# Two graph layers and two mixture-of-experts layers: bias by the last feature, fp16 hi/lo second products, a planned order of beats

## Chip, cores, metric

One core of one Trainium2 chip. The metric is the device time of one execution, in microseconds (us); lower is better. Before: 1156.69 us, median of 3 runs (1154.6 to 1160.1).

## What is computed

Four stages over x (128 graphs x 64 nodes x 128 features), each added to x after a layer norm without weights:

```python
x = x + gat(layernorm(x), adj, W, a)          # softmax(leaky(s1_i + s2_j) + log(adj + 1e-6)) @ (h W)
x = x + ffn0(layernorm(x))                    # gelu(x W1s + b1s) W2s + b2s, for all tokens, plus
                                              # 2 of 8 experts: gelu(x W1p[e] + b1p[e]) W2p[e] + b2p[e] (128 -> 512 -> 128)
x = x + elu(gate * f_hom + (1 - gate) * f_het)  # graph layer: theta, W_h, W_t, b_t, and adj with degree norm
x = x + ffn1(layernorm(x))                    # 2 of 8 experts chosen by x Wg + bg (128 -> 256 -> 128)
```

## The kernel before

The 8192 tokens lie in 16 blocks of 512 (`C` = 4 column blocks of 128 tokens). Kind "A" is the work of one block in the first graph stage, kind "C" in the second. Work is laid out in beats of 10 slots: `SEQ` gives one block per beat (16 A, then 16 C), and tables (`PE_AT`, `ACT_AT`, `DVE_AT`, `POOL_AT`, `SP_AT`) say in which beat after its start, and in which slot, each piece of a block stands on each engine. `order` walks these tables, and every engine issues its instructions in that order, in its own queue; they meet by semaphores. There are 40 beats, with hand-written lists of beats for the routed work.

After its layer norm a block's rows are written as fp16 high and low parts (`xhl`). The router (`top_two`, `ranks`, `give_slots`) works on groups of 4 blocks. POOL scatters the rows of a group to DRAM (`xs`), sorted by expert, one indirect DMA for 128 rows (L580), 32 of them per group; SP brings back units of 512 rows (`xs_t`), transposed. A unit F is 4 column blocks, each with an expert of its own, whose number is loaded into registers of PE at run time (L1138). In layer 0 a unit has 4 steps (512 hidden features in fours), in layer 1 it has 2; there are 40 units in each layer. The shared expert has one unit S per block, of 4 steps.

A step is `up_product` (L1142 the bias, a product with `is_of` over 512 columns; L1149 to L1151 three fp16 products per column block: high x high, high x low, low x high), a Gelu on ACT from PSUM to `h32` in fp32 (L694; L691 for S), and `down_product` (L1189, or L1176 for S: one fp32 product per column block, seen as two records in the trace; in the first step of a unit also a bias product per column block, L1186 or L1174). Down products follow `LAG` = 2 steps behind. PSUM holds two banks for up products, two for down products, three for the graph parts, and one for small results.

ACT copies a unit's sum to `ysb` (L699), SP stores it to `ys`, and POOL gathers two rows per token back, again 128 rows at a time (L595), 8 for a block; DVE adds them to X (L819 in layer 0, L1038 and L1040 in layer 1), and SP stores the result. The power -1/2 of each layer norm is POOL's (L570), in the same queue as scatters and gathers. At the start SP loads inputs and weights, and fills the scatter targets `xs` with zeros (L465); DVE and ACT split the first weights into fp16 high and low parts. The second weights stay in fp32.

Of the kernel before, what the change touches and what calls it, by code (L numbers as in the profile page):

```python
# [5 lines left out]
F32 = mybir.dt.float32  # L6
F16 = mybir.dt.float16
# [6 lines left out]
P = 128  # L14
D = 128
# [12 lines left out]
LAG = 2  # L28
GROUPS = (4, 4, 4, 4)
SLOTS = 10  # L30

# [3 lines left out]
    "A": ({"xa_tr": 2, "scores": 4, "wh": 4}, {"p_tr": 0, "att": 2}, {"logits_0": 1}, {}),  # L35
    "C": ({}, {"adj_tr": 0, "f": 0, "gate": 1, "het": 3, "hom": 3}, {}, {"logits_1": 2}),
}
ACT_AT = {
    "A": ({"xt_a": 2, "wh_copy": 5, "exp_a": 7}, {"pt_copy": 1, "hi_f": 7}, {}, {}),
# [3 lines left out]
    "A": ({"stats_a": 0, "norm_a": 2, "soft_1": 5, "soft_2": 6, "deg": 7, "num": 8},  # L43
          {"attend": 3, "stats_f": 4, "norm_f": 6, "low_f": 8}, {"lg_0": 1}, {}),
    "C": ({"comb": 0, "stats_b": 1, "norm_b": 3, "low_b": 4}, {"f_scale": 2, "mix_1": 5, "mix_2": 6},
          {"elu": 1, "stats_g": 2, "norm_g": 5, "low_g": 6}, {"lg_1": 2}),
}
POOL_AT = {
    "A": ({"rstd_a": 1}, {"rstd_f": 5}, {}, {}),
# [3 lines left out]
    "A": ({"adj_next": 9}, {"tr_f": 8}, {}, {}),  # L53
    "C": ({"adj_bd": 0, "tr_b": 5}, {}, {"tr_g": 7}, {}),
}
ROUTE_AT = {"top": 4, "ranks": 7, "slots": 8, "w_tanh": 8}


def mk_adj_ffn_kernel(
# [19 lines left out]
    ROUTES = [(layer, g) for layer in range(2) for g in range(NG)]  # L79


    SEQ = [("A", b) for b in range(NB)] + [("C", b) for b in range(NB)]
    BEATS = len(SEQ) + 8
    units_in = [[] for _ in range(BEATS)]
    jobs_in = [[] for _ in range(BEATS)]
    outs_in = [[] for _ in range(BEATS)]
    route_in = [[] for _ in range(BEATS)]

    def spread(items, table, beats):
        for n, item in enumerate(items):  # L90
            table[beats[n * len(beats) // len(items)]].append(item)

    def routed(layer, g):
        return [("F", layer, g, n) for n in range(UNITS[g])]

    def scatters(layer, g):
        return [("scatter", layer, g, j, k) for j in range(COLS[g]) for k in range(2)]

    def gathers(layer, b):
        return [("gather", layer, b, c, k) for c in range(C) for k in range(2)]  # L100

    for b in range(NB):
        units_in[b + 2].append(("S", b))
    for g in range(NG):
        last = START[g] + GROUPS[g] - 1
        route_in[last + 2].append((0, g))
        route_in[NB + last + 3].append((1, g))
        spread(scatters(0, g), jobs_in, list(range(last + 3, last + 6)))
        spread(routed(0, g), units_in, list(range(last + 7, last + 11)))
    for b in range(NB):  # L110
        jobs_in[NB + b - 1].extend(gathers(0, b))
    spread(routed(1, 0), units_in, [26, 27, 28])
    spread(routed(1, 1), units_in, [29, 30, 31])
    spread(routed(1, 2), units_in, [33, 34, 35])
    spread(routed(1, 3), units_in, [37])
    spread(scatters(1, 0), jobs_in, [23, 24, 25])
    spread(scatters(1, 1), jobs_in, [27, 28])
    spread(scatters(1, 2), jobs_in, [31, 32])
    spread(scatters(1, 3), jobs_in, [35])
    for g, beats in enumerate(((29, 30, 31, 32), (33, 34, 36, 36), (36, 36, 36, 36), (38, 38, 38, 38))):  # L120
        for b in range(GROUPS[g]):
            jobs_in[beats[b]].extend(gathers(1, START[g] + b))
            outs_in[min(beats[b] + 1, BEATS - 1)].append(START[g] + b)

# [1155 lines left out]
```

## Time and profile before

| | before |
|---|---|
| median of 3 runs | 1156.69 us |
| profiled execution | 1157.85 us |
| its span | 1156.1 us |
| PE busy | 945.7 us (82%), granted clock 0.894 of 2.4 GHz |
| POOL busy | 588.4 us (51%) |
| DVE busy | 500.1 us (43%) |
| ACT busy | 413.5 us (36%) |
| chain that ended last | PE 61%, POOL 14%, DVE 10%, issue 7%, DMA 5% |

The page gives busy times of whole engines; which engine holds up the kernel differs by stage, so the stages are read one by one below. "PEldq" and "PEq" are PE's sequencer, which issues weight loads and products; its register operations are not counted as busy time.

### The profile page before, as it was taken

The numbers are of one execution on the slowest core, as the hardware profiler recorded it, in microseconds if no ns is written. First come the engines' busy times: TensorE is split into PE (matmuls) and PEld (weight loads), VectorE is DVE, ScalarE is ACT, GpSimd is POOL, SyncE is SP. The second block draws the span as 40 slices with busy tenths as digits, with TensorE's granted clock in tenths as the row PEclk, the third lists the DMA queues.
The fourth block names the chain that finished last, engine by engine and source line by source line (L and its number), as shares of the span: only waits on it lengthen the run. The fifth ranks groups of instructions, "written<-read, shape, count | busy, mean of one in ns | idle before, by whom it ended". The sixth has DMA issues, their size and how long they took to land.

```text
span 1156.1 us, 23443 instructions
## 1 busy us (share of the span) xinstructions
PE 945.7 (82%) x8032; PEld 731.3 (63%) x8032; DVE 500.1 (43%) x1885; ACT 413.5 (36%) x642; POOL 588.4 (51%) x611
## 2 busy tenths in 40 slices
PE   5586878999999999999999999799599707937920
PEld 4465656777777777777777777576477505725710
DVE  5777677343353432634446443274248331300101
ACT  2453353443444433444444443244144312312300
POOL 2112663423034643467633676447663776477755
PEclk9997888999999999999999999798589866977965
DMA  8623343223322235354434443365445324626642
GB/s 233 165 65 85 93 112 64 62 57 79 72 60 59 71 81 97 79 101 102 116 79 98 98 108 74 79 133 124 114 109 122 101 69 104 153 89 126 136 129 70
DMA packets 248751, 114.62 MB, mean 99 GB/s; under 512 B 163450, under 2 KB 239284, under 8 KB 248644
## 3 DMA queue, kind: packets, MB, share of 16 engines
q1 hardware_dynamic: 232260, 79.54, 31.2%
q0 software_dynamic: 16384, 33.59, 10.2%
q8 instruction: 75, 1.23, 0.4%
q14 instruction: 32, 0.26, 0.1%
HBM read 32.33 MB, written 47.19 MB: 69 GB/s over the span
## 4 chain that ended last, share of the span: by engine, by line
PE 61%; POOL 14%; DVE 10%; issue 7%; DMA 5%; SPq 3%; ACT 0%; POOLq 0%; ACTq 0%
PE ps_y L1189 19%; POOL xs L580 8%; PE ps_h L1149 6%; PE ps_h L1142 6%; POOL gy L595 5%; PE ps_y L1176 5%; PE ps_h L1151 4%; PE ps_h L1150 4%; PE ps_y L1186 3%; DMA xt_f<-xhl 3%; DMA xs_t<-xs 1%; PE ps_s L1246 1%; PE ps_s L1078 1%; PE ps_s L1224 1%; PE ps_s L1046 1%
## 5 line engine op out<-in xcount | busy, mean ns | idle before, releaser
L580 POOL DMA_INDIRECT xs<-xhl,slot_u x256 | 258.1, 1008 | 124.4 <-issue 73.4
L595 POOL DMA_INDIRECT gy<-ys,slot_u x256 | 247.5, 967 | 99.9 <-issue 73.7
L694 ACT ACTIVATE h<-ps_h 128x512 f32<-128x512 f32 x240 | 141.7, 597 | 422.4 <-PE ps_h L1151 420.4
L1189 PE MATMUL ps_y<-w2p,h 128*128 x1280 | 208.9, 292 | 0.0
L1189 PEld LDWEIGHTS ps_y<-w2p,h 128*128 128x128 f32 x1280 | 164.5, 191 | 12.4
L1142 PE MATMUL ps_h<-is_of,brow 40*128 40x512 f16 x240 | 96.6, 403 | 84.1 <-DMA xs_t<-xs 75.7
L1189 PE MATMUL ps_y<-w,h 128*128 x640 | 131.0, 322 | 0.0
L1149 PE MATMUL ps_h<-xs_t,w1p_h 128*128 128x128 f16 x640 | 117.2, 222 | 0.0
L1151 PE MATMUL ps_h<-xs_t,w1p_l 128*128 128x128 f16 x640 | 115.5, 219 | 0.0
L1150 PE MATMUL ps_h<-xs_t,w1p_h 128*128 128x128 f16 x640 | 115.5, 219 | 0.0
L1189 PEld LDWEIGHTS ps_y<-w,h 128*128 128x128 f32 x640 | 93.6, 205 | 11.5
L1142 PEld LDWEIGHTS ps_h<-is_of,brow 40*128 40x128 f16 x240 | 22.4, 93 | 113.0 <-issue 88.3
L1176 PE MATMUL ps_y<-w2s,h 128*128 128x128 f32 x512 | 89.1, 306 | 0.0
L1149 PEld LDWEIGHTS ps_h<-xs_t,w1p_h 128*128 x640 | 62.3, 97 | 36.6 <-issue 36.6
L1176 PEld LDWEIGHTS ps_y<-w2s,h 128*128 128x128 f32 x512 | 75.2, 208 | 10.7 <-issue 2.2
L570 POOL TENSOR_TENSOR rs_f<-var_f,neg_half 128x4 f32<-128x4 f32 x16 | 16.8, 1049 | 117.2 <-DVE var_f L748 117.2
L1186 PE MATMUL ps_y<-brow,is_of 40*128 40x128 f16 x320 | 73.7, 230 | 0.3 <-ACT h L694 0.3
L1038 DVE TENSOR_TENSOR X<-X,gy 128x512 f32<-128x512 f32 x16 | 11.1, 694 | 133.3 <-DMA gy<-ys,slot_u 133.3
L1149 PE MATMUL ps_h<-xs_t,w_h 128*128 128x128 f16 x320 | 67.2, 240 | 0.0
L1151 PE MATMUL ps_h<-xs_t,w_l 128*128 128x128 f16 x320 | 67.1, 240 | 0.0
L1150 PE MATMUL ps_h<-xs_t,w_h 128*128 128x128 f16 x320 | 67.1, 239 | 0.0
L691 ACT ACTIVATE h<-ps_h,cols 128x512 f32<-128x512 f32 x64 | 43.9, 686 | 56.9 <-PE ps_h L1125 55.6
(197 smaller groups left out, 1745.6 us busy)
## 6 DMA issues: line engine op xcount, KB each, us to landing
ys<-ysb SPq DMA_DIRECT2D x80, 256.0 KB
xs<-adj_b SPq DMA_DIRECT2D x2, 2560.0 KB, 16.2
X<-in_x SPq DMA_DIRECT2D x16, 256.0 KB, 3.3
xs<-xhl,slot_u POOLq DMA_INDIRECT x256
gy<-ys,slot_u POOLq DMA_INDIRECT x256
result<-X SPq DMA_DIRECT2D x16, 256.0 KB
adj_a<-in_adj SPq DMA_DIRECT2D x16, 128.0 KB, 3.0
gy<-in_L_ffn_W1p SPq DMA_DIRECT2D x8, 256.0 KB, 4.0
```

The lines of the kernel that those rows point to most:

```text
L570: pool.tensor_tensor(ln.rs[:], ln.var[:], neg_half[:, 0:C], ALU.pow).then_inc(ln.rstd, 1)
L580: pool.indirect_dma_start(xs_d[r % 2], bass.IndirectOffsetOnAxis(ap=slot_u[:, r, k, j:j + 1], axis=0), xhl[:, r % 2, j, :], None).then_inc ...
L595: pool.indirect_dma_start(gy[:, n % 2, k, c, :], None, ys_d[layer, GROUP_OF[b]], bass.IndirectOffsetOnAxis(ap=slot_u[:, r, k, c0 + c:c0 + ...
L691: act.activation(h32[b % 4][:], ps_h[b % 2][:], ACT.Gelu, bias=cols[:, k:k + 1], scale=1.0 / WSCALE).then_inc(gelu, 1)
L694: act.activation(h32[b % 4][:], ps_h[b % 2][:], ACT.Gelu, scale=1.0 / WSCALE).then_inc(gelu, 1)
L1142: pe.matmul(h[:], brow[:, B1[layer] + k * P:B1[layer] + (k + 1) * P], chosen, start=True, stop=False, skip_group_check=True)
L1149: pe.matmul(h[:, t], wh, xs[:, 0, t], start=False, stop=False, skip_group_check=True)
L1150: pe.matmul(h[:, t], wh, xs[:, 1, t], start=False, stop=False, skip_group_check=True)
L1151: ins = pe.matmul(h[:, t], wl, xs[:, 0, t], start=False, stop=i == TPU - 1, skip_group_check=True)
L1176: ins = pe.matmul(o, h32[q % 4][:, c * P:(c + 1) * P], w2s[:, k, :], start=False, stop=last, skip_group_check=True)
L1186: pe.matmul(o, is_of[0:BR, r, 1, tile:tile + 1].to_broadcast([BR, P]), brow[:, B2[layer]:B2[layer] + D], start=c == 0, stop=False, skip_gr ...
L1189: ins = pe.matmul(o, h32[q % 4][:, c * P:(c + 1) * P], w, start=False, stop=last, skip_group_check=True)
```

## The change

1. The bias of every first product is carried by the last feature. A normalised row sums to zero over its features, so the last weight row is subtracted from the others, the last row of the weights is replaced by the bias, and the last feature of `xn` is held at 1 (`normalised` writes 127 columns). L1142 goes, with the bias products of the gate and the bias of the Gelu in S. The subtraction is DVE's (`weight_sub`), on 13 pieces of first weights, each with three transfers in place of one.
2. The second products are fp16 high/low, as the first are. ACT runs the Gelu twice (fp32 `h32`, fp16 `hhi`), DVE forms `hlo`, and `down_product` has three products per column block. The second weights are split too; the weights are now 26 pieces, prepared three per beat.
3. The parts of A are spread over four beats in place of two (three), and their slots are moved. The small PSUM bank goes; small results share a graph bank, and up products have three banks. `LAG` is 3. The groups are 3, 4, 5 and 4 blocks.
4. The scores of A take a full product with `wa1_rep` (128 x 128 per column block) in place of one column.
5. `plan` sets the beats: at most 10 steps (8 routed beside a shared unit's 4) and 16 jobs of POOL per beat, A blocks first, `xhl` as 10 places for blocks of either layer, three scatter targets in place of two.

```diff
-LAG = 2
-GROUPS = (4, 4, 4, 4)
+LAG = 3
+GROUPS = (3, 4, 5, 4)
+STEPS_IN_BEAT = 10
+JOBS_IN_BEAT = 16
+PIECES_IN_BEAT = 3
+PLACES = 10
+XS = 3
...
+            gathers("E", 1, todo_e, 2)
+
+            steps = 0
+            if shared and part0.get(("A", shared[0]), t) + 4 <= t:
+                units_in[t].append(("S", shared.pop(0)))
+                steps += SH
+            for l, g in ROUTES:
+                while ffn[l, g] and not scatters[l, g] and scattered_at[l, g] < t and steps < STEPS_IN_BEAT:
+                    units_in[t].append(ffn[l, g].pop(0))
+                    steps += (K0, K1)[l]
...
+                i = FIRSTS.index(n)
+                last, landed = last_rows(n), last_in[i % LASTS]
...
+                    sp.dma_start(stage[0:D - 1, at], src[0:D - 1].rearrange("d (k p) -> d k p", p=P)).then_inc(done, 16)
+                    sp.dma_start(stage[D - 1:D, at], bias.rearrange("(u k p) -> u k p", u=1, p=P)).then_inc(done, 16)
+                    sp.dma_start(last[0:D - 1, at], src[D - 1:D].rearrange("u (k p) -> u k p", p=P)
+                                 .to_broadcast([D - 1, k, P])).then_inc(landed, 16)
...
-                for k in range(2):
+                for k in range(XS):
                     sp.dma_start(xs_d[k].rearrange("(p a) d -> p a d", p=P),
...
                     act.wait_ge(up, b + 1)
+                    need(act, h_low, b - 1)
+                    act.activation(h32[b % 2][:], ps_h[b % 3][:], ACT.Gelu, scale=1.0 / WSCALE)
                     need(act, down, b - 3)
...
+                    act.activation(hhi[b % 4][:], ps_h[b % 3][:], ACT.Gelu, scale=1.0 / WSCALE).then_inc(gelu, 1)
...
+                if name == "low":
+                    dve.wait_ge(gelu, b + 1)
+                    need(dve, down, b - 3)
+                    dve.tensor_tensor(hlo[b % 4][:], h32[b % 2][:], hhi[b % 4][:], ALU.subtract).then_inc(h_low, 1)
...
-                pe.matmul(h[:], brow[:, B1[layer] + k * P:B1[layer] + (k + 1) * P], chosen, start=True, stop=False,
-                          skip_group_check=True)
...
-                pe.wait_ge(gelu, q + 1)
+                pe.wait_ge(h_low, q + 1)
...
+                for c in range(C):
+                    o = y[:, c * D:(c + 1) * D]
+                    t = slice(c * P, (c + 1) * P)
+                    if u[0] == "S":
+                        wh, wl = w2s_h[:, k, :], w2s_l[:, k, :]
+                    else:
+                        e = experts[n][c * P // T]
+                        wh = w2_h[u[1]][:, bass.ds(e, 1), k, :].rearrange("p e d -> p (e d)")
+                        wl = w2_l[u[1]][:, bass.ds(e, 1), k, :].rearrange("p e d -> p (e d)")
+                    pe.matmul(o, hhi[q % 4][:, t], wh, start=False, stop=False, skip_group_check=True)
+                    pe.matmul(o, hlo[q % 4][:, t], wh, start=False, stop=False, skip_group_check=True)
+                    ins = pe.matmul(o, hhi[q % 4][:, t], wl, start=False, stop=last, skip_group_check=True)
```

## Rows read from the trace of the kernel before

**Rows 1.** Busy us (count) by stage: PE, PEld, DVE, ACT, POOL; clock, DMA share, GB/s.

```profile
0.00:205.00 205.00, 148.51 (x940) 113.37 (x941) 143.97 (x576) 82.70 (x121) 69.38 (x91) 0.90 0.44 115
205.00:733.00 528.00, 513.11 (x4750) 405.07 (x4747) 224.70 (x865) 219.03 (x345) 250.07 (x246) 0.98 0.38 84
733.00:1000.00 267.00, 204.57 (x1705) 154.38 (x1705) 113.06 (x413) 86.71 (x134) 161.68 (x162) 0.79 0.47 109
1000.00:1156.00 156.00, 79.48 (x644) 58.48 (x643) 18.37 (x32) 25.07 (x42) 107.23 (x112) 0.76 0.46 112
```

**Rows 2.** Timeline of POOL in the tail: start us, us, instruction, idle before it.

```profile
1001.14 1.00 POOL L580 DMA_INDIRECT xs<-xhl,slot_u  x1 [12.19 <-DVE slot_u L943]
...
1041.96 0.98 POOL L595 DMA_INDIRECT gy<-ys,slot_u  x1 [0.30 <-issue]
...
1109.25 0.94 POOL L595 DMA_INDIRECT gy<-ys,slot_u  x1 [7.36 <-DMA ys<-ysb]
1110.50 0.94 POOL L595 DMA_INDIRECT gy<-ys,slot_u  x1 [0.31 <-issue]
```

**Rows 3.** Timeline of PE, one routed step of layer 0.

```profile
501.94 0.22 PE L1151 MATMUL ps_h<-xs_t,w1p_l 128*128 128x128 f16 x1
501.99 1.11 PE L1189 MATMUL ps_y<-w2p,h 128*128 x8
503.03 0.39 PE L1142 MATMUL ps_h<-is_of,brow 40*128 40x512 f16 x1
503.35 0.23 PE L1149 MATMUL ps_h<-xs_t,w1p_h 128*128 128x128 f16 x1
```

**Rows 4.** Timeline of PE, down products in a unit's first step.

```profile
508.21 0.23 PE L1186 MATMUL ps_y<-brow,is_of 40*128 40x128 f16 x1
...
508.79 0.23 PE L1186 MATMUL ps_y<-brow,is_of 40*128 40x128 f16 x1
```

**Rows 5.** Chain of work that ended last, "hom" of two blocks, two beats apart.

```profile
523.59 1.81 PE ps_s L1246 x8
...
584.52 1.81 PE ps_s L1246 x8
```

**Rows 6.** Timeline of PE, part of a shared step.

```profile
140.24 0.38 PE L1125 MATMUL ps_h<-xt_f,w1s_h 128*128 128x512 f16 x1
140.46 1.05 PE L1176 MATMUL ps_y<-w2s,h 128*128 128x128 f32 x8
141.35 1.02 PE L1205 MATMUL ps_s<-xt_a,wa_rep 128*128 128x512 f32 x2
```

**Rows 7.** Lines 1149, 1189, 1138 on PE's sequencer: count, ns, first and last start.

```profile
L1149 PEldq FUSED_REGOPS  x4: 46/48/51, 804.5 to 805.2; - x4
...
L1189 PEldq FUSED_REGOPS  x4: 37/40/42, 805.6 to 806.0; - x4
...
L1138 PEldq TENSOR_LOAD <-texp_i x80: 327/332/802, 200.0 to 1095.4; - x80
```

**Rows 8.** Timeline of PE where the array had run dry, third and fourth column block.

```profile
786.58 0.23 PE L1149 MATMUL ps_h<-xs_t,w_h 128*128 128x128 f16 x1
...
786.82 0.23 PE L1149 MATMUL ps_h<-xs_t,w_h 128*128 128x128 f16 x1
```

**Rows 9.** Timeline of ACT, two Gelus in a row.

```profile
803.49 1.06 ACT L694 ACTIVATE h<-ps_h 128x512 f32<-128x512 f32 x2
```

**Rows 10.** Timeline of DVE, the low part of a block's rows.

```profile
945.20 0.68 DVE L759 TENSOR_TENSOR xhl<-xn_g,xhl 128x512 f16<-128x512 f32 x1
```

**Rows 11.** Timeline of POOL at the same time.

```profile
945.96 1.37 POOL L580 DMA_INDIRECT xs<-xhl,slot_u  x1 [0.30 <-issue]
```

**Rows 12.** Timeline of SP's queue during the zero fill.

```profile
13.51 9.59 SPq L465 DMA_DIRECT2D xs<-adj_b  x2
23.15 8.49 SPq L471 DMA_DIRECT2D gcn_f<-in_L_gnn_theta  x1
```

**Rows 13.** Timeline of DVE, start of beat 8.

```profile
131.17 0.87 DVE L742 BATCH_NORM_STATS2 st_a<-X 128x6 f32<-128x128 f32 x4
```

More of the change, by code:

```diff
@@ L78, in mk_adj_ffn_kernel @@
     TILES_MAX = max(TILES)
[L79 to L123, printed above, removed]
+    EPP = C // K1
@@ L125, in mk_adj_ffn_kernel @@
+    PLACE = {}
+    BEATS = plan()
+    prep_in = [list(range(t * PIECES_IN_BEAT, min((t + 1) * PIECES_IN_BEAT, PIECES))) for t in range(BEATS)]
     units = [u for t in range(BEATS) for u in units_in[t]]
@@ L143, in stream @@
             yield q, ("up", q)
+            if q and q - 1 not in flush_after:
+                yield q, ("low", q - 1)
+            if q in flush_after:
+                yield q, ("low", q)
             waiting.append(q)
@@ L169, in order @@
             items, jobs = slots_of_beat(t)
+            for b in outs_in[t]:
+                yield "store", b
             for s in range(SLOTS):
                 for part in (3, 2, 1, 0):
-                    if 0 <= t - part < len(SEQ):
+                    if 0 <= t - part and SEQ[t - part]:
                         kind, b = SEQ[t - part]
@@ L243, in mk_adj_ffn_kernel @@
         xs_t = [sb(f"xs_t{k}", [P, 2, UNIT], F16) for k in range(4)]
-        h32 = [sb(f"h32_{k}", [P, BLK]) for k in range(4)]
+        h32 = [sb(f"h32_{k}", [P, BLK]) for k in range(2)]
+        hhi = [sb(f"hhi_{k}", [P, BLK], F16) for k in range(4)]
+        hlo = [sb(f"hlo_{k}", [P, BLK], F16) for k in range(4)]
         ysb = sb("ysb", [P, 3, BLK])
@@ L385, in route_no @@
         def route_no(layer, g):
-            return layer * NG + g
+            return ROUTES.index((layer, g))
         def place(layer, b):
@@ L393, in xhl_of, with rows_gone @@
         def xhl_of(layer, b):
-            r, c0 = place(layer, b)
-            return xhl[:, r % 2, c0:c0 + C, :]
-        def scatter_total(r):
-            return sum(16 * 2 * COLS[ROUTES[i][1]] for i in range(r % 2, r + 1, 2))
+            return xhl[:, PLACE["AC"[layer], b][0]]
+        def rows_gone(eng, layer, b):
+            was = PLACE["AC"[layer], b][1]
+            if was:
+                g = GROUP_OF[was[1]]
+                eng.wait_ge(scattered[route_no("AC".index(was[0]), g)], 16 * 2 * COLS[g])
         def last_step(layer, g):
@@ L405, in f_no, with halves, last_rows @@
             return KIND_NO[UNIT_NO["F", layer, g, n]]
-        def stage(n):
-            return gy[:, (n % 4) // 2, n % 2]
+        def halves(n):
+            w, kind, e = PIECE[n]
+            if kind == "s":
+                return (w1s_h[:], w1s_l[:]) if w == 1 else (w2s_h[:], w2s_l[:])
+            both_h, both_l = (w1_h, w1_l) if w == 1 else (w2_h, w2_l)
+            if kind == "p":
+                return both_h[0][:, e], both_l[0][:, e]
+            return tuple(r[1][:, e:e + EPP].rearrange("p e k f -> p (e k) f") for r in (both_h, both_l))
+        def last_rows(n):
+            return ysb[:, FIRSTS.index(n) % LASTS].rearrange("p (c d) -> p c d", c=C)
         block = ctx.enter_context(nc.Block())
@@ L451, in setup @@
[L451 to L456 removed]
+                for t in range(2):
+                    for n in prep_in[t]:
+                        weight_piece(n)
@@ L889, in first_of_equal @@
                                       ALU.is_equal).then_inc(r_top, 1)
-                logits = lg[:, r % 2, 0:n, :]
+                logits = lg[:, layer, 0:n, :]
                 last = START[g] + GROUPS[g] - 1
```

576 lines of the change are left out of this document (315 added, 261 removed).

## The prediction, made before the changed kernel was run

> **What bounds the kernel now.** I read the busy times by stage first [rows 1]. DVE sums to 500 us over the four stages and ACT to 414 of 1156, so neither is the bound. Until 205 us only attention blocks and shared experts run, and PE is busy for 149 of 205; from 205 to 733 PE is busy for 513 of 528 us, at a mean granted clock of 0.98 (nearly always the 2.4 GHz level); from 733 to 1000 PE has 205 of 267 and POOL 162; from 1000 on PE has 79 of 156. So the middle 528 us are PE's and the rest is not. The end is POOL's: the last 32 scatters start at 1001.1 and the first gather behind them at 1042.0, so 1.28 us each; gathers follow every 1.25 us, with one wait of 7.4 us for the last expert outputs [rows 2].
>
> What PE's middle is made of: a routed step (one quarter of a unit in layer 0, one half in layer 1) takes 2.04 us. The four fp32 second products, in 8 records, and the turn back to fp16 take 1.04 us (501.99 to 503.03), the bias product over 512 columns 0.32 us, then twelve fp16 products go at 0.056 us each, 0.67 us in all [rows 3]. In the first step of a unit's second product each of the four column blocks also has a bias product in fp16: a block then takes 0.58 us and not 0.26 [rows 4], so 4 x 0.32 = 1.28 us per unit. Layer-0 units: 4 x 2.04 + 1.28 = 9.44 us; layer-1 units: 2 x 2.04 + 1.28 = 5.36 us; with 40 of each, 592 us. A check: from one block's "hom" to that of two blocks later is 60.9 us [rows 5], and these two beats hold 20 steps and 5 units, 47.2 us; the other 13.7 are graph parts, logits and one stall, near 6 to 7 us per block.
>
> **PE after the change, counted for the array.** The bias products over 512 columns go, 240 of them; a second product is twelve fp16 products (0.67 us) in place of 1.04; the bias of the second product now stands between fp16 neighbours, 0.056 us. A step is 24 x 0.056 = 1.34 us, a layer-0 unit 5.6, a layer-1 unit 2.9: 340 us in place of 592. A shared step goes from 3 x 0.22 + 0.89 [rows 6] to 3 x 0.22 + 0.67 us.
>
> **PE after the change, counted for issuing.** This is the term I trust most against the first count. Each product on a weight of an expert found at run time needs a register operation on PE's sequencer. In one restart after a stall the four such operations of L1149 start between 804.5 and 805.2 us, and those of L1189 between 805.6 and 806.0 [rows 7]: about 0.24 us for a column block with three products, 0.12 us for one with a single fp32 product. Where the array had run dry, the third and fourth column blocks start 0.24 us apart, though three products need 0.17 us [rows 8]. Before, this is hidden: 4 x 0.24 + 4 x 0.12 = 1.4 us of issuing per 2.04 us of array. After, the down product has the form of the up product (three products and two addresses per block), so a step needs 8 x 0.24 = 1.93 us of issuing against 1.34 of array. Per unit the load of the expert numbers (0.33 us [rows 7]) with its waits and the bias products add some 0.75 us (my estimate from its 0.33 and two waits): 8.5 us per layer-0 unit and 4.6 per layer-1 unit, 524 us in all. So routed work gains 68 us, not 252. Bounds for a step: 1.34 us (issuing is hidden) and 2.04 us (nothing gained). I take 1.93, as both [rows 7] and [rows 8] show the same 0.24.
>
> **What the other engines get.** ACT runs Gelu twice per step: two in a row take 1.06 us [rows 9], so +0.53 x 304 = 161 us. DVE gets one subtraction per step, 512 columns fp32 to fp16, 0.68 us by the nearest row [rows 10]: +207 us. Thirteen more pieces of weights to split and thirteen subtractions of the last row add some 18 us to DVE and 8 to ACT. ACT goes to about 585 and DVE to about 720 us of a span near 1060. In the middle stage DVE's 225 us [rows 1] become about 395 of 490 (208 steps x 0.68, and some 30 for two more blocks and the routes): not the bound, but every down product now stands behind a DVE instruction that is queued behind the graph's work (the waits for gathers and for POOL's power among it), where before only ACT lay between. Cover: three banks and four hhi/hlo buffers, two to three steps, some 5 us.
> POOL has the same 512 jobs. One of its jobs took 1.37 us, not the 0.98 of [rows 2], right behind DVE's subtraction of two SBUF tiles [rows 10, 11]. [...] Where POOL binds (the last two stages, 46 steps before the last scatters) I take 46 x 0.2 to 0.4 us, 9 to 18 us, as an upper bound and 5 us in the sum.
>
> **The front.** SP's queue is held up by the zero fill of the scatter targets: two fills of 2.56 MB block it from 13.5 us for 9.6 us, and the next transfer for 8.5 more [rows 12]. The change fills three of 3.1 MB, so 18.1 x 9.4/5.2 = 33 us, and puts 16 transfers for weights ahead of them (some 0.5 us of SP each). SP comes free near 55 us, and the pieces that beat 2 splits on DVE land near 63. DVE's in-order queue waits for them. Beats 2 to 7 then take 18 to 21 us each (before: beat 8 starts at 131 us [rows 13], 16.4 us per beat; more DVE work per beat now), so beat 8 starts at about 182 us, 51 later than before. In return the first routed unit comes two beats earlier.
>
> **The sum.** The plan in the diff, worked through, gives 45 beats; the last route is ready in beat 35. Beats 8 to 26 hold 160 routed steps, 12 shared units and 18 blocks. Issuing and array without any overlap: 40 x 8.5 + 12 x 5.5 + 18 x 6 = 514 us; if the queue hides all of the static work, 400. I take 490, since in each beat the two alternate ten times and the queue is short. Beats 27 to 35: 46 routed steps, 136 jobs of POOL at 1.29 us; four beats with ten steps at 27 us (10 x 1.93 + 5 x 0.75 + 4), five bound by POOL's 16 jobs and two powers, 22 us: 218 us. The tail: 32 x 1.28 + 96 x 1.25 + 8 = 169 us (before 155 from 1001.1 on [rows 2]: two more blocks are gathered behind the last scatters, and the 7.4 us wait goes). 182 + 490 + 218 + 169 = 1059 us of span. The profiled execution took 1157.9 us with a span of 1156.1, and the median of the runs is 1156.7, so span and median are within 1 us: 1060 us.
>
> **Rivals.**
> 1. Issuing does not bind (the addresses are reused, or queued far ahead). Then the middle is bound by DVE at about 395 to 425 us, and the time is 990 to 1000. Against it: [rows 8]. Chance 0.13.
> 2. The other side: the array's clock. When the sequencer leaves gaps of a third in every step, the granted clock may fall to 1.2 GHz. Rows: in the stage that never lets PE rest it is 0.98, in those with gaps 0.79 and 0.76 [rows 1]. At 1.2 GHz a step needs twice 1.34 = 2.68 us, 0.75 more than issuing, 180 us over 240 steps: 1240 us. It decides for "slower" once some 0.57 of the routed steps run low (0.57 x 180 = 103 us). [...] Chance 0.12, time near 1180 (two thirds low).
> 3. Lockstep: DVE's late subtraction holds PE and ACT in each beat, 3 us for each of 28 beats. For it: DVE's share of the middle goes from 43% to 80%, in one queue with the graph; against it: the depth of two to three steps. 1060 + 84 = 1145. Chance 0.14.
> 4. The change doesn't do what it says for the time: the routed stage is bound elsewhere and the front's 50 us and the longer tail eat the rest, 1155. Chance 0.04.
> My forecast has 0.57, with 1010 to 1105 as its own range.
>
> **How the numbers follow.** Range 1000 to 1165: it leaves out most of rival 1 and of rival 2, near 0.2 in all. A measurement of this kernel can tell about 0.5% (6 us) from no change. Faster: 0.57 + 0.13 + 0.12 of rival 3 = 0.82 with a little of rival 2 left out; same: 0.05; slower: 0.13, nearly all rival 2.
>
> **What would show it.** In the profile after: L1142's bias group gone and twelve fp16 products of the down group in 0.96 us and not 0.67, with "issue" ahead of the weight loads; a routed step of 1.9 to 2.0 us; granted clock above 0.85 in the middle; DVE's subtraction at 304 x 0.68; SP blocked for some 30 us before 60 us; the last scatters starting near 890 us and a tail of 169 us. Steps of 1.4 us prove rival 1, a clock near 0.5 rival 2, PE waiting on the subtraction rival 3.

## The result, and the profile after

The changed kernel takes 1321.2 us (1319.7 to 1322.3) where the kernel before took 1158.4 on the same chip: a ratio of 1.140, 95% interval 1.1375 to 1.143. I had predicted 1060 us, 1000 to 1165, and faster with a chance of 0.82. The profiled execution took 1319.65 us, with a span of 1317.9. The page of the kernel after, its busy slices first (a digit is 33 us), then the two POOL groups and two groups of the new work:

```profile
PE   0102000362259899989789978967734842858300
DVE  1102000783377987788778786777755941513211
DMA  1005501321243246223345626635734644658332
L683 POOL DMA_INDIRECT xs<-xhl,slot_u x256 | 284.7, 1112 | 96.4 <-issue 75.3
L698 POOL DMA_INDIRECT gy<-ys,slot_u x256 | 263.8, 1030 | 125.5 <-issue 71.7
L1124 DVE TENSOR_TENSOR hlo<-h,hhi 128x512 f16<-128x512 f32 x304 | 208.9, 691 | 190.1 <-ACT hhi L789 182.5
L789 ACT ACTIVATE hhi<-ps_h 128x512 f16<-128x512 f32 x304 | 182.3, 600 | 0.0
```

For the first 230 us (seven digits) no engine has more than two tenths of a slice, and the DMA engines are busy only in the fourth and fifth digit (the zero fill, L569). The subtraction is 304 x 0.691 us as predicted (0.68), a Gelu 0.60.

The same stages as in the sum of the prediction (up to the start of beat 8, beats 8 to 26, 27 to 35, tail), in the windows of the kernel after:

```profile
core 0: us, PE busy (x) PEld busy (x) DVE busy (x) ACT busy (x) POOL busy (x), PEclk, DMA share, GB/s
0.00:393.00 393.00, 79.91 (x549) 59.81 (x550) 119.78 (x415) 61.24 (x105) 51.84 (x75) 0.66 0.25 69
393.00:904.00 511.00, 449.04 (x5848) 380.80 (x5847) 403.36 (x1262) 340.84 (x597) 304.27 (x265) 0.95 0.44 94
904.00:1132.00 228.00, 125.05 (x1604) 109.11 (x1605) 131.89 (x432) 97.70 (x165) 159.20 (x150) 0.76 0.52 112
1132.00:1318.00 186.00, 76.61 (x944) 61.12 (x943) 45.36 (x72) 47.89 (x89) 127.21 (x128) 0.74 0.50 115
```

| stage | predicted | after | difference |
|---|---|---|---|
| to beat 8 | 182 | 393 | +211 |
| beats 8 to 26 | 490 | 511 | +21 |
| beats 27 to 35 | 218 | 228 | +10 |
| tail | 169 | 186 | +17 |
| sum | 1059 | 1318 | +259 |

The bounds of the stages are the first statistics of a block (DVE, tile st_a or st_b) that opens beats 0, 8 and 27, and the last route's slots on DVE. The front answers to [rows 12, 13]: its DMA share is 0.25 while it lasts nearly four tenths of a millisecond, so something serial may stand in it. SP's queue in the front, from the timeline (start, duration of the issue, DMA, count):

```profile
9.63 0.36 SPq L537 DMA_DIRECT2D gy<-in_L_ffn_W1s  x1
10.04 3.80 SPq L538 DMA_DIRECT2D gy<-in_L_ffn_b1s  x1
...
35.16 9.80 SPq L537 DMA_DIRECT2D gy<-in_L_ffn_W1p  x1
45.00 10.19 SPq L538 DMA_DIRECT2D gy<-in_L_ffn_b1p  x1
55.24 0.44 SPq L539 DMA_DIRECT2D ysb<-in_L_ffn_W1p  x1
...
97.10 9.89 SPq L506 DMA_DIRECT2D X<-in_x  x1
```

The 1 KB rows of layer 1's matrices take half of that each (the same view, later):

```profile
290.42 5.34 SPq L538 DMA_DIRECT2D gy<-in_L_ffn_b  x1
```

L537 loads 127 rows of 2 KB of a weight matrix, L538 one row (its bias), L539 broadcasts the matrix's last row over 127 partitions. Each pair holds SP for some 20 us, even where the transfer that is issued has one row (10.19 us for L538 at 45.00): it waits behind the 127-row transfers issued before it. The load of a block of X at 97.10 stands behind them all. While it does, the DMA engines have a share of one sixteenth and move 25 GB/s (a window of the same stretch):

```profile
35.00:45.00 10.00, 0.00 (x0) 0.00 (x0) 0.00 (x0) 0.00 (x0) 0.00 (x0) 1.00 0.07 25
```

And the in-order queue of DVE waits for each of them (its waits, us in total, times, longest):

```profile
DVE het_b L803 <- DMA ysb<-in_L_ffn_W1p: 60.1, 1, 60.1
DVE gy L803 <- DMA ysb<-in_L_ffn_W: 48.5, 3, 21.1
DVE gy L803 <- DMA ysb<-in_L_ffn_W1p: 40.2, 3, 20.6
```

In the middle the routed step looks as predicted. Two steps of the kernel after, the first product of each column block (answers to [rows 3] and [rows 8]):

```profile
837.99 0.22 PE L1274 MATMUL ps_y<-w2p_h,hhi 128*128 x1
...
838.25 0.21 PE L1274 MATMUL ps_y<-w2p_h,hhi 128*128 x1
...
838.48 0.22 PE L1274 MATMUL ps_y<-w2p_h,hhi 128*128 x1
...
838.71 0.22 PE L1274 MATMUL ps_y<-w2p_h,hhi 128*128 x1
...
838.94 0.23 PE L1235 MATMUL ps_h<-xs_t,w1p_h 128*128 128x128 f16 x1
...
840.86 0.23 PE L1235 MATMUL ps_h<-xs_t,w1p_h 128*128 128x128 f16 x1
```

Each column block starts 0.23 to 0.28 us after the one before, in the down product (L1274) as in the up product (L1235, at 838.94, 839.22, 839.46 and 839.69), though its three products follow 0.06 us apart. A step takes 838.94 to 840.86, 1.92 us; I had predicted 1.93.

### The profile page after: what moved, and what is told of

It is laid out like the page before. It is cut to its first block, busy times and chain, and to the rows that moved or that the text cites. A ratio compares the mean times of both kernels' runs of the same rounds, so it can differ in the third digit from the quotient of the medians.

```text
span 1317.9 us, 27222 instructions
## 1 busy us (share of the span) xinstructions
PE 730.6 (55%) x8942; PEld 610.9 (46%) x8942; DVE 700.4 (53%) x2177; ACT 547.7 (42%) x955; POOL 642.5 (49%) x616
## 3 DMA queue, kind: packets, MB, share of 16 engines
q8 instruction: 86, 1.41, 0.5%
## 4 chain that ended last, share of the span: by engine, by line
PE 29%; SPq 22%; POOL 18%; DVE 11%; issue 9%; DMA 5%; ACT 5%; POOLq 0%; ACTq 0%; DVEq 0%
POOL xs L683 9%; SPq L538 8%; POOL gy L698 7%; SPq L537 6%; PE ps_h L1235 5%; PE ps_y L1274 4%; PE ps_y L1276 3%; PE ps_h L1237 3%; PE ps_y L1275 3%; PE ps_h L1236 3%; DMA xs_t<-xs 2%; DVE hlo L1124 2%; ACT hhi L789 2%; DMA ysb<-in_L_ffn_W1p 2%; SPq L569 2%
## 5 line engine op out<-in xcount | busy, mean ns | idle before, releaser
L683 POOL DMA_INDIRECT xs<-xhl,slot_u x256 | 284.7, 1112 | 96.4 <-issue 75.3
L698 POOL DMA_INDIRECT gy<-ys,slot_u x256 | 263.8, 1030 | 125.5 <-issue 71.7
L1124 DVE TENSOR_TENSOR hlo<-h,hhi 128x512 f16<-128x512 f32 x304 | 208.9, 691 | 190.1 <-ACT hhi L789 182.5
L787 ACT ACTIVATE h<-ps_h 128x512 f32<-128x512 f32 x304 | 182.5, 600 | 260.9 <-PE ps_h L1237 179.9
L789 ACT ACTIVATE hhi<-ps_h 128x512 f16<-128x512 f32 x304 | 182.3, 600 | 0.0
L1235 PE MATMUL ps_h<-xs_t,w1p_h 128*128 128x128 f16 x640 | 135.6, 229 | 18.4 <-DMA xs_t<-xs 9.1
L1236 PE MATMUL ps_h<-xs_t,w1p_h 128*128 128x128 f16 x640 | 133.2, 225 | 0.0
L1237 PE MATMUL ps_h<-xs_t,w1p_l 128*128 128x128 f16 x640 | 132.9, 225 | 0.0
L1274 PE MATMUL ps_y<-w2p_h,hhi 128*128 x640 | 129.3, 222 | 2.3 <-DVE hlo L1124 2.1
L1275 PE MATMUL ps_y<-w2p_h,hlo 128*128 x640 | 129.0, 221 | 0.0
L1276 PE MATMUL ps_y<-w2p_l,hhi 128*128 x640 | 128.7, 221 | 0.0
L1235 PE MATMUL ps_h<-xs_t,w_h 128*128 128x128 f16 x320 | 74.9, 241 | 82.1 <-DMA xs_t<-xs 68.3
L1235 PEld LDWEIGHTS ps_h<-xs_t,w1p_h 128*128 x640 | 63.7, 100 | 39.6 <-issue 22.3
L1235 PEld LDWEIGHTS ps_h<-xs_t,w_h 128*128 x320 | 33.5, 105 | 96.4 <-issue 86.6
L1237 PE MATMUL ps_h<-xs_t,w_l 128*128 128x128 f16 x320 | 73.0, 236 | 0.0
L1274 PEld LDWEIGHTS ps_y<-w2p_h,hhi 128*128 128x128 f16 x640 | 62.9, 98 | 17.3 <-issue 3.6
```

The source lines that it names most:

```text
L683: pool.indirect_dma_start(xs_d[r % XS], bass.IndirectOffsetOnAxis(ap=slot_u[:, r, k, j:j + 1], axis=0), xhl_of(layer, START[g] + j // C)[: ...
L698: pool.indirect_dma_start(gy[:, n % 2, k, c, :], None, ys_d[layer, GROUP_OF[b]], bass.IndirectOffsetOnAxis(ap=slot_u[:, r, k, c0 + c:c0 + ...
L787: act.activation(h32[b % 2][:], ps_h[b % 3][:], ACT.Gelu, scale=1.0 / WSCALE)
L789: act.activation(hhi[b % 4][:], ps_h[b % 3][:], ACT.Gelu, scale=1.0 / WSCALE).then_inc(gelu, 1)
L1124: dve.tensor_tensor(hlo[b % 4][:], h32[b % 2][:], hhi[b % 4][:], ALU.subtract).then_inc(h_low, 1)
L1235: pe.matmul(h[:, t], wh, xs[:, 0, t], start=True, stop=False)
```

## The experiments

All times are medians; "split" is the base of most runs. They ran on several chips, where the kernel before took 1157.0 to 1161.5 us, so between runs the ratios to it are compared, and a difference of a few us is not told apart. The stages of the changed kernel and its variants are in one table behind the last.

**A transfer of 127 rows by itself.** The kernel before with loads of one weight matrix (rows of 2 KB) behind its last store, one at a time, two of each row count.

```diff
             sp.wait_ge(stored, 16 * NB)
+            for rows_n in (128, 127, 126, 124, 120, 112, 96, 64, 15, 1):
+                for _ in range(2):
+                    sp.dma_start(w2s[0:rows_n], W1s[0:rows_n].rearrange("d (k p) -> d k p", p=P)).then_inc(probe, 16)
+                    n_probe += 1
+                    sp.wait_ge(probe, 16 * n_probe)
```

> The kernel before, with 20 loads of the shared first weights added behind its end, one at a time: 128, 127, 126, 124, 120, 112, 96, 64, 15 and 1 rows of 2 KB, each twice. It measures the disputed cost alone. Theory: 128, 112, 96 and 64 rows (multiples of 16) land in 2 to 4 us; 127 rows need 127 x 0.084 = 10.7 us and some 2 us of latency, 126, 124 and 120 nearly as much, 15 rows 3 us. Rival (the source or the broadcast is slow, not the row count): all sizes land in 2 to 4 us.

Windows around one load each of 128, 127, 126, 124 and 112 rows (the last columns are granted clock, DMA share and GB/s):

```profile
1156.70:1158.30 1.60, 0.00 (x0) 0.00 (x0) 0.00 (x0) 0.00 (x0) 0.00 (x0) 0.50 0.69 164
1162.10:1173.60 11.50, 0.00 (x0) 0.00 (x0) 0.00 (x0) 0.00 (x0) 0.00 (x0) 0.50 0.06 23
1187.00:1188.60 1.60, 0.00 (x0) 0.00 (x0) 0.00 (x0) 0.00 (x0) 0.00 (x0) 0.50 0.59 161
1192.40:1196.00 3.60, 0.00 (x0) 0.00 (x0) 0.00 (x0) 0.00 (x0) 0.00 (x0) 0.50 0.25 71
1207.90:1209.10 1.20, 0.00 (x0) 0.00 (x0) 0.00 (x0) 0.00 (x0) 0.00 (x0) 0.50 0.69 191
```

By the packets of the trace, from the first packet's start to the last one's end: 128 rows 1.48 and 1.36 us, 127 rows 11.36 and 11.04, 126 rows 1.47 and 1.41, 124 rows 3.54 and 3.60, 120 rows 1.28 and 1.26, 112 rows 1.18 and 1.26, 15 rows 0.48 and 0.44. In the two 127-row loads 123 and 125 of the 127 packets of 2 KB take 84 ns, one after another. The share of 0.06 is one engine of sixteen; 124 rows have 0.25, four of sixteen. Beside its rows each load has small packets of 4 bytes, and their number is 16 for 128 rows, 1 for 127, 14 for 126, 4 for 124, 15 for 120, 16 for 112, 96 and 64, 15 for 15, and 1 for 1 row. In each of these ten row counts that number is the largest up to 16 that divides it, and the DMA share goes with it where it can be told: 0.06 with 1, 0.25 with 4, 0.69 with 16. Other row counts were not run. From a load's last packet to the next load's first 1.15 to 1.72 us pass, where I had some 2. My own theory was right for 127 rows and wrong for 126, 124 and 120, which I had expected to take nearly as long.

**The cure in the changed kernel ("split").** Each 127-row transfer of a weight matrix becomes two, of 112 and 15 rows.

```diff
-                    sp.dma_start(stage[0:D - 1, at], src[0:D - 1].rearrange("d (k p) -> d k p", p=P)).then_inc(done, 16)
+                    for rs in (slice(0, 112), slice(112, D - 1)):
+                        sp.dma_start(stage[rs, at], src[rs].rearrange("d (k p) -> d k p", p=P)).then_inc(done, 16)
```

(and the same for the broadcast of the last row)

> The changed kernel, each transfer of 127 rows (weights and the broadcast last row) cut into one of 112 and one of 15 rows. Theory: a transfer of 127 rows goes through one DMA engine, one 2 KB packet after another at 84 ns, 10.7 us each, and SP's queue stands behind them; 112 rows spread over 16 engines. Then beat 8 starts near 190 to 210 us and not 393, and the time is 1115 to 1150 us, below the kernel before. Rival (the number of bytes, the three zero fills, or the longer issue list in SP's queue hold the front): with more transfers it stays above 1290 us.

Measured: 1126.2 us, ratio to the kernel before 0.969 (0.967 to 0.971). 195 us of the 1321 go, and with them the sign of the result. Beat 8 starts at 198 us and not at 393; the other three stages stay within 2 us. Of the serial time (18 transfers of 2 KB rows at 10.7 us, 16 of 1 KB rows at 5.3, 278 us in all) some 83 had lain beside other work. SP's queue after the cure:

```profile
9.52 0.98 SPq L538 DMA_DIRECT2D gy<-in_L_ffn_W1s  x2
...
24.51 21.01 SPq L572 DMA_DIRECT2D xs<-adj_b  x3
45.57 10.88 SPq L576 DMA_DIRECT2D xt_g<-in_L_gnn_theta  x1
...
72.45 2.95 SPq L578 DMA_DIRECT2D xt_g<-in_L_gnn_b_t  x1
75.45 0.79 SPq L538 DMA_DIRECT2D het_b<-in_L_ffn_W1p  x2
```

The weights now take 0.8 to 1.0 us for two. What is left is the zero fill (L572, 21 us) and, behind it, the GCN matrices, which the change also loads as 127 rows and one (L576 to L578); the weights of beat 2 are issued at 75.5 us, where I had them landing at 63, and DVE waits for them:

```profile
DVE het_b L806 <- DMA ysb<-in_L_ffn_W1p: 41.9, 1, 41.9
```

**One part of the change in the kernel before ("before_127").** Nothing but 127 rows and one row in place of 128, in its loads of first weights.

```diff
-                    sp.dma_start(stage(n), W1p[n - 1].rearrange("d (k p) -> d k p", p=P)).then_inc(stage_in[n % 4], 16)
+                    for r0, r1 in ((0, 127), (127, 128)):
+                        sp.dma_start(stage(n)[r0:r1], W1p[n - 1][r0:r1].rearrange("d (k p) -> d k p", p=P))\
+                          .then_inc(stage_in[n % 4], 16)
```

(and the same for W1s and W1)

> The kernel before, with each of its transfers of first weights (9 of them 128 rows of 2 KB, and 8 of 128 rows of 1 KB) cut into 127 rows and 1 row, as the change has it; nothing else. One part of the change alone. A transfer of 127 rows took 11.3 us where one of 128 took 1.4. Theory (the row count alone makes the time): five are queued in the setup, so 40 us and more are lost in the first beats, and up to 10 us in each of the next, where nothing hides them: 1200 to 1240 us in place of 1158. Rival (the cost in the changed kernel was from its many transfers together with the zero fill, and the single ones lie beside other work): within 10 us of 1158.

Measured: 1200.7 us against 1157.0, ratio 1.0385 (1.035 to 1.042), +43.6 us. Beat 3 starts at 97 us and not at 54, 43 us later, and beat 8 at 193 and not at 150: the whole loss lies there. Four of the loads are in the setup (not five, as I had expected), and SP comes out of the setup at 68 us and not at 34. The next load is issued at 69.0 us, and with a transpose behind it makes up the rest before beat 3. The loads of the later beats are hidden: beat 8 is as late as beat 3. (4 x 10.7 us comes to the same 43 us, but the trace divides it into 34 and 9.) So the same loads cost nothing when they come one per beat behind other transfers, and nearly their whole time at the start of an in-order queue.

**The rest of the front ("gcn_cut", "late_fill").** First the gate's and the GCN's 127-row transfers cut too; then also the zero fills moved from the setup behind the weights of beats 0 to 2.

```diff
                 for n, src in ((THETA, theta), (WH, W_h), (WT, W_t)):
-                    sp.dma_start(gcn_f[0:D - 1, n], src[0:D - 1]).then_inc(layer1_in, 16)
-                    sp.dma_start(gcn_n[0:D - 1, n], src[D - 1:D].to_broadcast([D - 1, D])).then_inc(layer1_in, 16)
+                    for r0, r1 in ((0, 112), (112, D - 1)):
+                        sp.dma_start(gcn_f[r0:r1, n], src[r0:r1]).then_inc(layer1_in, 16)
+                        sp.dma_start(gcn_n[r0:r1, n], src[D - 1:D].to_broadcast([r1 - r0, D])).then_inc(layer1_in, 16)
```

> The kernel with its 127-row weight transfers cut at row 112 (1126 us), with the 127-row transfers of the gate and of layer 1's three GCN matrices cut in the same way. In the run before, those of the GCN matrices held SP from 45.6 to 75.4 us (seven issues, 2.95 to 10.9 us each) and DVE waited 41.9 us for the next weights. Theory (a transfer over 127 rows runs on one DMA engine, and SP is held behind it): thirteen issues of some 0.4 us in place of seven of 3 us, the weights of beat 2 are issued near 57 us, and all later marks move by 16 to 20 us: 1106 to 1110 us. Rival (it is the zero fill's traffic that holds SP until near 75 us, whatever is queued behind it): 1122 to 1126 us.

Measured: 1115.4 us, ratio 0.963 (0.959 to 0.967). Beat 3 starts at 86 us and not at 99, beat 8 at 184 and not at 198: 13 and 14 us where I had expected 16 to 20, and the time fell by 11. The direction is the theory's, the size a miss: some of the 30 us was the fill's traffic, which stands in front of whatever is queued behind it.

```diff
                 if name == "w_load":
                     weight_piece(b)
+                    if (b + 1) % PIECES_IN_BEAT == 0 and (b + 1) // PIECES_IN_BEAT - 3 < XS:
+                        fill((b + 1) // PIECES_IN_BEAT - 3)
```

> The same as the run with the GCN transfers cut, with the three zero fills of the scatter targets (21 us of SP in one piece in the run before) moved behind the weight transfers of beats 0, 1 and 2, one behind each, with a semaphore each; the first is needed by a scatter only in beat 6. Theory (the front is bound by SP's queue alone): DVE's wait for the weights of beat 2 falls below 5 us, beats 0 to 7 take 17 to 19 us each, beat 8 starts near 165 us and not at 198, and the time is 1085 to 1100 us, below both kernels. Rival (the fills hold each later beat's adjacency and transposes by 7 us each, as they held the weights): 1105 to 1115 us, no better than the run before.

Measured: 1085.2 us (1084.0 to 1089.1), ratio 0.938 (0.933 to 0.942), faster than both kernels. Beats 3 and 8 start at 54 and 157 us. SP is held as before, but in three pieces, and it is the adjacency of a later block that stands behind each:

```profile
29.57 0.79 SPq L539 DMA_DIRECT2D het_b<-in_L_ffn_W1p  x2
...
35.99 0.69 SPq L583 DMA_DIRECT2D xs<-adj_b  x1
36.80 9.49 SPq L513 DMA_DIRECT2D adj_a<-in_adj  x1
...
51.67 11.12 SPq L513 DMA_DIRECT2D adj_a<-in_adj  x1
...
69.97 7.70 SPq L513 DMA_DIRECT2D adj_a<-in_adj  x1
```

DVE's longest wait for weights is now 2.5 us. The three later stages are 513, 229 and 185 us, as in split: the front passes through to the end in full, and nothing of it is given back. A later fill was not tried in the kernel before, whose own two fills hold SP for 18 us [rows 12]; so the 6% against that kernel are not all the change's.

**What a routed step costs ("static", "no_third", "no_second").** Static addresses in place of those of the experts found at run time; then the down product without its third product, or without its second.

```diff
-                    _, experts[n] = nc.values_load_multi_w_load_instructions(
...
+                    experts[n] = [(m * TPU + i) % E for i in range(TPU)]
...
-                        wh = w2_h[u[1]][:, bass.ds(e, 1), k, :].rearrange("p e d -> p (e d)")
+                        wh = w2_h[u[1]][:, e:e + 1, k, :].rearrange("p e d -> p (e d)")
```

(and so for the other three weight operands)

> As split, but the expert of each tile is fixed when the kernel is built (tile number mod 8), not loaded from the routing, so rows go through wrong experts. It takes all register operations (16 per routed step) and the 80 loads of expert numbers off PE's sequencer and leaves the array's work as it is. Issuing theory: a routed step goes from 1.93 to about 1.35 us where nothing else binds, and the time falls by 40 to 120 us against split. Rival (ACT's two Gelus, DVE's subtraction and the graph's waits set the pace): it falls by under 20 us.

> As split, but each second product leaves out its third term (high part of the hidden values times low part of the weights), so part of the second product is not computed. It takes 4 array products of 0.056 us and 4 address operations with their issue (0.45 us) from each routed step. If the routed step is bound by issuing (1.93 us), it falls to about 1.5 us and the time by 40 to 100 us against split; if it is bound by the array, by at most 4 x 0.056 x 304 = 68 us, and by the same in shared steps; if ACT, DVE or waits between engines bind, by under 20 us.

> The kernel with cut weight transfers (1126 us), without the product of the low half of the activations with the high half of the weights (the results lose that term); the Gelu and subtraction that make the low half stay, and so do both expert addresses of each column block. It takes the same 0.22 us of array time per step as the run that left out the third product (1104 us), but none of the issuing. Theory (a routed step is bound by issuing, 0.24 us per column block): within 5 us of 1126. Rival (the array's time counts, as the queue in front of it hides the issuing): 1100 to 1108 us, like that run.

Measured: static 1103.9 us (0.950, 0.948 to 0.952), no_third 1104.4 (0.951, 0.949 to 0.953), no_second 1118.8 (0.967, 0.964 to 0.971), against 1126.2 for split (0.969, 0.967 to 0.971). By the ratios no_second is not told apart from split, as the issuing theory had it. Static and no_third gain 22 us, near the rivals' "under 20" and far from the 40 us and more of the theory.

The register operations that static takes away stand on PE's sequencer ("PEldq"). In the kernel before these are, at three lines of 960 column blocks each:

```profile
L1149 PEldq FUSED_REGOPS  x960: 46/46/51, 200.6 to 1099.1; - x192
L1151 PEldq ALU_OP  x960: 32/32/42, 200.8 to 1099.6; - x192
L1189 PEldq FUSED_REGOPS  x960: 37/37/42, 208.4 to 1102.8; - x192
```

L1150, on the weights of L1149, has none: three products have two operations, not one each as the words of the prediction have it (its sum counts two). The changed kernel has 960 each at L1235, L1237, L1274 and L1276, and static none at its four lines. The busy times of PE and PEld leave them out: the load of the expert numbers at 1048.0 us takes 0.33 us, and in the window over it neither is busy at all (the first two of the busy times):

```profile
L1138 PEldq TENSOR_LOAD <-texp_i x1: 333/333/333, 1048.0 to 1048.0; - x1
1048.00:1048.30 0.30, 0.00 (x0) 0.00 (x0) 0.00 (x0) 0.00 (x0) 0.04 (x1) 0.50 1.39 127
```

Each weight load of L1149 starts after its operation (the first with the first, the second with the second, and so on). Between 205 and 711 us the lead is 1.62 us in the median of the kernel before and under 2.6 in nine of ten: issuing was hidden there. In split (L1238) the median is 0.10 us, the least there is, and nine of ten are under 0.85.

Near the end, where units of layer 1 follow each other with no graph between them, seven intervals from one unit's end (ACT's copy of ps_y) to the next take 34 us in split, 34 in no_second, 26 in static and 26 in no_third: 4.8, 4.9, 3.7 and 3.7 us per unit, all at a granted clock of 1.00. In static a step there takes what the array needs, 987.17 to 988.51 or 1.34 us, and its column blocks start 0.17 us apart (the first two, and the first of the next step):

```profile
987.17 0.22 PE L1236 MATMUL ps_h<-xs_t,w_h 128*128 128x128 f16 x1
...
987.34 0.22 PE L1236 MATMUL ps_h<-xs_t,w_h 128*128 128x128 f16 x1
...
988.51 0.22 PE L1236 MATMUL ps_h<-xs_t,w_h 128*128 128x128 f16 x1
```

There the sequencer sets the pace: array time taken away with no address (no_second) changes nothing, and addresses taken away do. I had put a layer-1 unit at 4.6 us. But over the whole middle static gains only 10 us of 513, and no_third 11. In static PE's busy time in the middle falls from 451 to 413 us, and its idle time grows from 62 to 90: what the faster steps free is waited away. (In no_third the granted clock of the middle is 0.90 and not 0.95, which may hide some of its gain.) My 0.24 us per column block is right as a pace, and it isn't what the middle waits for most of the time.

**DVE's subtraction ("twice_sub", "no_low", "no_sub").** The subtraction done twice; then the low half left out altogether; then the low half left out, but with ACT's second Gelu kept.

```diff
+                    dve.tensor_tensor(hlo[b % 4][:], h32[b % 2][:], hhi[b % 4][:], ALU.subtract).then_inc(h_tmp, 1)
+                    dve.wait_ge(h_tmp, b + 1)
                     dve.tensor_tensor(hlo[b % 4][:], h32[b % 2][:], hhi[b % 4][:], ALU.subtract).then_inc(h_low, 1)
```

> The kernel with cut weight transfers (1126 us), with DVE's subtraction of every step done twice, one behind the other: 304 x 0.69 = 210 us more on DVE, and a short wait of DVE on itself between them. In the stage from 198 to 711 us DVE was busy for 404 of 513 us, PE for 451. Theory (there PE's issuing binds and DVE has 109 us to spare): that stage's 208 steps add 144 to 156 us to DVE, 550 to 560 us, so the stage grows by some 45 to 60 us, the front and the stages behind it by 10 to 20: 1180 to 1205 us. Rival (the graph's work and the steps are in lockstep with DVE's queue already, rival 3 of the prediction): each added subtraction shows in full, 0.7 us x 250 to 304 steps, 1300 to 1335 us. Third (DVE has true slack): below 1150 us.

Measured: 1217.3 us (1.051, 1.045 to 1.057). The middle grows from 513 to 591 us, 78 us, while DVE's busy time there grows from 404 to 540 us, 137 us. Somewhat over half of it shows and the rest is slack: the time is above the theory's 1180 to 1205 us and far below the rival's 1300.

```diff
                     act.wait_ge(up, b + 1)
-                    need(act, h_low, b - 1)
-                    act.activation(h32[b % 2][:], ps_h[b % 3][:], ACT.Gelu, scale=1.0 / WSCALE)
...
-                    dve.tensor_tensor(hlo[b % 4][:], h32[b % 2][:], hhi[b % 4][:], ALU.subtract).then_inc(h_low, 1)
...
-                    pe.matmul(o, hhi[q % 4][:, t], wh, start=False, stop=False, skip_group_check=True)
-                    pe.matmul(o, hlo[q % 4][:, t], wh, start=False, stop=False, skip_group_check=True)
+                    pe.matmul(o, hhi[q % 4][:, t], wh, start=False, stop=False, skip_group_check=True)
```

> The kernel with cut weight transfers (1126 us), without the low half of the hidden activations: the second Gelu, DVE's subtraction and the product of the low half are all left out (the results lose that term), and the down product waits for the first Gelu alone. It takes 210 us from DVE, 182 from ACT and a sixth of the routed array time, and leaves both expert addresses per column block. Theory (issuing bounds the middle, and only the array's sixth and POOL's slower jobs are gained): 1095 to 1110 us. Rival 3 (PE and ACT held by DVE's late subtraction in each beat): the middle falls from 513 to some 430 us and the time to 1030 to 1060 us.

Measured: 1053.3 us (0.910, 0.905 to 0.915), as rival 3 had the time, with a middle of 470 us where it had 430.

> The kernel with cut weight transfers (1126 us), without DVE's subtraction and without the product of the low half (the results lose that term); ACT's second Gelu stays, with nobody behind it. It lies between the run that left out the product alone (1119 us) and the one that left out second Gelu, subtraction and product (1053 us), 66 us apart, and divides these 66 us between ACT's 182 us and DVE's 210 us. If DVE's queue is the lockstep (rival 3): 1055 to 1075 us. If ACT's second Gelu is: 1105 to 1119 us. If each carries its share of the path from one product to the next (0.60 us and 0.69 us): near 1085 us.

Measured: 1061.4 us (0.915, 0.909 to 0.922), a middle of 478. From no_second (1118.8) the subtraction takes 57 us. ACT's second Gelu takes 8 more, but the intervals of the two ratios overlap. The windows of split's and of no_sub's middle:

```profile
198.00:711.00 513.00, 451.27 (x5848) 383.88 (x5846) 403.59 (x1262) 340.77 (x596) 303.11 (x265) 0.95 0.44 94
```

```profile
191.00:669.00 478.00, 424.43 (x4992) 350.49 (x4990) 275.84 (x1056) 337.08 (x595) 269.42 (x264) 0.94 0.49 100
```

DVE falls from 404 of 513 us to 276 of 478, while ACT hardly changes and PE falls by 27 us, to 424 (435 already in no_second, by the product left out); nobody is at 100% in either. In split the engines wait for each other in a ring (waits of the middle):

```profile
DVE hlo L1127 <- ACT hhi L792: 81.2, 77, 5.6
ACT h L790 <- PE ps_h L1240: 69.6, 58, 7.6
ACT h L790 <- DVE hlo L1127: 25.3, 21, 4.5
PE ps_y L1277 <- DVE hlo L1127: 4.3, 3, 3.0
PE ps_s L1198 <- DVE both L993: 22.7, 5, 9.0
```

PE itself waits for the subtraction for less than 8 us (these 4.3, and 3.3 in the first steps of units); its longest wait is for the router's work on DVE (`both`). So what the subtraction costs is shown by leaving it out and by doubling it; that it works through DVE's full queue is argued from these waits. Leaving it out also makes POOL's jobs faster, and no run takes the one without the other.

The subtraction also costs POOL. Its two groups in no_sub, against the 1112 and 1030 ns above and the 1008 and 967 of the kernel before:

```profile
L686 POOL DMA_INDIRECT xs<-xhl,slot_u x256 | 261.8, 1023 | 101.1 <-issue 75.2 <-DVE slot_u L1033 17.9 <-PE ps_h L1236 7.7
L701 POOL DMA_INDIRECT gy<-ys,slot_u x256 | 248.9, 972 | 120.9 <-issue 82.0 <-DMA ys<-ysb 27.9 <-DVE X L915 11.1
```

Of the 104 ns that a scatter costs more than before, 89 go with the subtractions, and 58 of the 63 ns of a gather; [rows 10, 11] had shown it for one job. In split 92 scatters lie beside a subtraction for more than 0.3 us and take 1255 ns in the mean, and 123 lie beside none and take 1030; 70 gathers beside one take 1126 ns, 152 without one 987. So not every subtraction slows a job. With the subtractions doubled (twice_sub) a scatter takes 1083 ns and a gather 1024, not more than the 1110 and 1026 of split.

The stages of the changed kernel and its variants, in us:

| run | to beat 8 | 8 to 26 | 27 to 35 | tail | span |
|---|---|---|---|---|---|
| after | 393 | 511 | 228 | 186 | 1318 |
| split | 198 | 513 | 228 | 186 | 1125 |
| gcn_cut | 184 | 515 | 229 | 186 | 1114 |
| late_fill | 157 | 513 | 229 | 185 | 1084 |
| static | 197 | 503 | 225 | 176 | 1101 |
| no_third | 197 | 502 | 227 | 178 | 1104 |
| no_second | 197 | 508 | 228 | 185 | 1118 |
| twice_sub | 201 | 591 | 239 | 185 | 1216 |
| no_sub | 191 | 478 | 219 | 170 | 1058 |
| no_low | 190 | 470 | 220 | 171 | 1051 |

## Why the prediction was wrong

**The front: this step failed.** "The change ... puts 16 transfers for weights ahead of them (some 0.5 us of SP each)". Their bytes are those of the kernel before, and I priced them by what the old 128-row loads take. Two for each matrix have 127 rows; each runs on one DMA engine, 10.7 us for the rows of 2 KB, and an in-order SP and an in-order DVE wait for them: beat 8 starts 211 us late, and the cure brings 195 of these back. The diff shows the 127 ("[0:D - 1]"), and no row of the kernel before has a transfer of such a shape; its nearest rows were no bound for it. With 112 and 15 rows the same kernel takes 1126 us, inside my range and on my side. The zero fill itself was right in size (33 us predicted, 21 of SP and 11 of the next transfer measured). One slip besides: the start at 131 us of [rows 13] is that of beat 7 of the kernel before, not of beat 8, which starts at 150; the 16.4 us per beat drawn from it should have been 18.7, and "51 later than before" 32. It moved no term of the sum, since I had taken 18 to 21 us for the new beats.

**The middle: the size right, the reason half right.** I had 490 us and it took 511. The step of 1.93 us and the pace of 0.24 us per column block stand in the trace. I took 490 because "the queue is short"; the rows I had did not show its length, only the leads above do (1.62 us in the median before). But I had made the sum as if issuing filled the beats, and gave rival 3 (DVE's late subtraction in a ring with PE and ACT) 3 us per beat on top, with a chance of 0.14. The runs turn that round: without the run-time addresses the middle is 10 us shorter, without the subtraction 30 (508 to 478, by no_second and no_sub). "The depth of two to three steps" isn't cover enough when DVE's queue is at 79% and shared with the graph. That the late subtraction holds the other engines, as rival 3 had it, is shown by its cost; over the whole kernel it is 57 us, where I had 84, and POOL's faster jobs are in these 57. The sign that I had named for it, PE waiting on the subtraction, is hardly there (less than 8 us in split's middle): ACT and DVE wait. What else holds the middle at 470 us when the low half is gone was not tried; no run took the addresses and the subtraction away together.

**Beats 27 to 35 and the tail.** Predicted 218 and 169, measured 228 and 186. In beats 27 to 35 a scatter takes 1.08 us and a gather 1.03, with 0.30 us between two jobs: 1.38 and 1.33 us where I had 1.29. For 136 jobs that is the 10 us. I took 5 us for the subtractions' hold on POOL in both stages, an estimate from the one job of [rows 10, 11]; without them (no_second to no_sub) the two are 9 and 15 us shorter. In the tail the jobs were nearly as predicted (1.36 and 1.27 us for my 1.28 and 1.25). There are two waits of 5.6 us that I hadn't counted, for DVE's sum of the block gathered before; in no_sub they are gone, 11 of the 15 us:

```profile
POOL gy L698 <- issue: 28.6, 94, 0.3
POOL gy L698 <- DVE X L1131: 11.2, 2, 5.6
```

**The clock, rival 2.** The granted clock is 0.95 in the middle after, and 0.98 before [rows 1]: gaps of some 0.06 us in every column block (0.23 less 3 x 0.056) did not bring it down to the lower level. The clock in these traces is either 1.00 or 0.50 of full speed; windows of the kernel before (the third column from the end is the clock):

```profile
732.00:746.00 14.00, 10.72 (x77) 7.68 (x78) 3.13 (x16) 2.17 (x4) 3.71 (x4) 0.50 0.31 58
748.00:758.00 10.00, 10.00 (x95) 7.59 (x95) 8.58 (x27) 4.80 (x9) 5.98 (x6) 1.00 0.59 126
```

At 0.50 products of 128 columns start 0.107 us apart (733.70 to 734.66), at 1.00 0.056 [rows 3], so a step at 0.50 needs 24 x 0.107 = 2.57 us, where I had 2.68. The traces give the clock only as a share; the GHz of the table before and of the prediction are no more than an estimate, from 128 columns in 0.107 us at 0.50, 1.2 per ns, and twice that at 1.00. What brings the clock down was not tried. Rivals 1 and 4 fall too: steps take 1.92 us, not 1.4, and the routed work does gain: from beat 8 to the end the kernel before takes 1006 us and split 927.

## What to carry to other kernels

Look at the row count of each transfer that a change cuts or shifts by one: 127 rows in place of 128 is no small edit but took nearly eight times as long here (11.4 us for 1.5), and on a queue that is in order it is paid once for everybody behind it (in before_127 beats 3 and 8 both start 43 us late). An operation that a change adds to an engine at half load need not be free when the engine stands in a ring (product, Gelu, subtraction, product) and has other work in its queue (DVE: 57 us of the time less without the subtraction, the middle 78 us longer for 137 us more of it); measure such a thing by leaving it out and by doubling it. And a change of many parts can hold a gain and a loss several times its size: here a row count of 127 and one early fill, neither of which the change needs, made the difference between 14% slower and 6% faster.

## What the runs showed that I had not expected

A 127-row load took 11.4 and 11.0 us, a 128-row load 1.5 and 1.4, a 126-row load 1.5 and 1.4, a 124-row load 3.5 and 3.6. Cut into 112 and 15 rows, both parts together are issued in 1.0 us. In the kernel before, such loads cost 43 us at the start (four in the setup and the next one), and the later ones nothing. On PE, four column blocks with two run-time addresses each start 0.23 us apart, and four products fewer per step left the spacing of units that follow each other at 4.8 to 4.9 us, while four run-time addresses fewer (with four products fewer as well) took it to 3.7.
